# A masked cross-attention in a two-layer model kernel: the exponential of three of eight head pairs read from the scores' PSUM bank, with the negative row maximum as its bias

**Trace summary.** The page is one execution under the profiler, slowest core; times in us unless marked ns, Lnnn a source line. Parts: engine busy times, 40 slices in busy tenths (PEclk is TensorE's granted clock), DMA queues, the critical chain, the costliest instruction groups (busy, mean ns, idle before and its releaser), DMA issues. The chain is left out here.

```text
span 1484.1 us, 42826 instructions
## 1 busy us (share of the span) xinstructions
PE 1240.8 (84%) x18024; PEld 929.4 (63%) x18024; DVE 971.4 (65%) x2158; ACT 757.3 (51%) x1459; POOL 491.0 (33%) x463
## 2 busy tenths in 40 slices
PE   2999757766795799879975899999999997799998
PEld 2888622222564577657744677777777776666665
DVE  1999678999797699747734455555555553266666
ACT  1676567774496577656674334444344441222222
POOL 2556435675113365434420132332423322000000
PEclk9999968999799699979998899999999997699999
DMA  7000000000000000000020000000000000000001
GB/s 233 16 16 16 2 12 0 1 0 1 0 1 1 24 18 20 2 2 2 2 57 1 2 4 3 4 3 4 3 4 4 3 3 3 12 17 17 22 17 39
DMA packets 21502, 21.95 MB, mean 15 GB/s; under 512 B 2960, under 2 KB 20032, under 8 KB 20928
## 3 DMA queue, kind: packets, MB, share of 16 engines
q1 hardware_dynamic: 19872, 18.65, 4.3%
q10 hardware_dynamic: 1440, 0.57, 0.1%
HBM read 16.53 MB, written 2.10 MB: 13 GB/s over the span
## 5 line engine op out<-in xcount | busy, mean ns | idle before, releaser
L1912 DVE TENSOR_TENSOR m_masked<-m_lower,all_pack_cst 128x1024 f32<-128x1024 f32 x64 | 78.1, 1221 | 93.1 <-PE m_lower L1699 93.1
L2078 PE MATMUL s_up<-s_xT,s_expert_weights 128*128 128x512 f32 x272 | 131.1, 606 | 0.0
L1826 POOL TENSOR_TENSOR m_q_factors<-all_pack_cst,m_c 128x512 f32<-128x512 f32 x16 | 16.8, 1049 | 305.1 <-DVE m_c L1889 305.1
L973 PE MATMUL b_y_bank<-b_states_c,all_pack_cst 128*128 128x512 f32 x128 | 77.5, 706 | 44.7 <-DVE b_states_c L927 43.3
L2051 ACT ACTIVATE s_gates<-s_up,s_expert_weights 128x512 f32<-128x512 f32 x68 | 46.7, 687 | 132.3 <-PE s_up L2078 132.3
L1791 ACT ACTIVATE m_inverse_T<-m_change 128x512 f32<-128x512 f32 x64 | 38.2, 597 | 120.4 <-PE m_change L1687 120.4
L733 POOL TENSOR_TENSOR b_inverse_u<-b_inverse,b_sqrt_delta_x 128x512 f32<-128x512 f32 x64 | 79.6, 1272 | 48.5 <-ACT b_inverse L802 47.5
L2158 DVE SCALAR_TENSOR_TENSOR s_gated<-s_up,s_expert_weights,s_gates 128x512 f32<-128x512 f32 x68 | 51.0, 750 | 62.7 <-ACT s_gates L2051 62.5
L2105 PEld LDWEIGHTS s_down<-s_down_weights,s_gated 128*128 128x128 f32 x544 | 71.4, 191 | 32.9 <-issue 31.3
L1636 PE MATMUL m_front<-m_hT,all_pack_w_e 128*128 128x128 f32 x512 | 83.1, 307 | 1.8 <-DVE m_q_products L1900 1.2
L1699 PE MATMUL m_lower<-m_inverse,m_k_products 32*128 32x64 f32 x2048 | 74.0, 280 | 11.4 <-ACT m_outT L1798 6.3
(11 more groups left out here) (422 smaller groups left out, 3310.5 us busy)
## 6 DMA issues: line engine op xcount, KB each, us to landing
s_expert_weights<-in_experts_dram SPq DMA_DIRECT2D x17, 193.5 KB, 2.4
all_pack_w_e<-in_w_e_dram SPq DMA_DIRECT2D x1, 2056.0 KB, 17.6
a_context<-in_ctxT_dram SPq DMA_DIRECT2D x16, 128.0 KB, 2.2
dc_context<-in_ctxT_dram SPq DMA_DIRECT2D x16, 128.0 KB, 2.2
all_pack_w_d<-in_w_d_dram SPq DMA_DIRECT2D x1, 1408.0 KB, 14.0
all_pack_w_c<-in_w_c_dram SPq DMA_DIRECT2D x1, 1026.0 KB, 10.2
turned_rows<-all_x_tiles SPq DMA_DIRECT2D x4, 256.0 KB, 3.0
all_residual_tiles<-turned_rows SPq DMA_DIRECT2D x4, 256.0 KB, 4.7
```

What stands on the lines that cost most here:

```text
L973: pe.matmul(yp[:, s // NSTATE % 2, :], k.c["ident"], hc[:, s % 4, :], start=False, stop=s % NSTATE == NSTATE - 1).then_inc(added, 1)
L1912: dve.tensor_tensor(Ym[:, :, :, :], Yp[:, :, 0:256].rearrange("p q (g n) -> p q g n", n=64), k.c[f"lvl{l}"].unsqueeze(1).unsqueeze(1).to_b ...
L2078: mm = pe.matmul(up[:, c % 2, h, :], w[p % 2]["fc1"][:, h * F1:(h + 1) * F1], xT[:, chunk(c)], start=True, stop=True)
```

**Timings so far.**

- median of 3 runs: 1488.07 us (1482.72 to 1495.39)
- profiled execution: time, span: 1485.92 us, 1484.1 us
- whole span busy: PE, DVE, ACT, POOL: 84%, 65%, 51%, 33%
- stage dc: first scores to last turned probabilities: about 495 to 628 us of the span
- within dc, 566 to 582 us (16 us): busy PE, DVE, ACT, POOL: 14.95, 15.73, 12.77, 9.51 us

**Computes.**

```python
def _mha(x, ctx, mask, qw, qb, kw, kb, vw, vb):        # H = 16 heads, D = 128
    q = _split_heads(x @ qw + qb)
    k = _split_heads(ctx @ kw + kb)
    v = _split_heads(ctx @ vw + vb)
    scores = jnp.einsum('bqhd,bkhd->bhqk', q, k) / np.sqrt(D // H).astype(np.float32)
    if mask is not None:
        scores = scores + mask
    probs = jax.nn.softmax(scores, axis=-1)
    out = jnp.einsum('bhqk,bkhd->bqhd', probs, v)
    return out.reshape(x.shape[0], x.shape[1], D)
...
def _L1_xattn_ref(input_tensor, ctx_tensor, ctx_attn_mask, ...):
    ca = _mha(input_tensor, ctx_tensor, ctx_attn_mask, cq_w, cq_b, ck_w, ck_b, cv_w, cv_b)
    x = _self_output(ca, input_tensor, co_w, co_b, co_g, co_be)
...
    x = x + _L0_xattn_ref(_layernorm(x, axis=-1), ctx_1024, mask, ...)   # stage "a"
    x = x + _L0_attn_ref(...)                                            # scan
    x = x + _L0_ffn_ref(...)                                             # experts
    x = x + _L1_xattn_ref(_layernorm(x, axis=-1), ctx_1024, mask, ...)   # stages "dc", "ds", feed-forward
    x = x + _L1_attn_ref(...)                                            # fast-weight memory
    x = x + _L1_ffn_ref(...)                                             # shared experts
```

**Change tried.** It acts in stage dc alone (masked, one tap), in half 1 alone. VectorE's subtraction L1 covers five of eight pairs; for the other three, ScalarE first makes the negative of their row maxima (a copy with scale -1), then runs three exponentials of 128 x 128 from PSUM with that as bias, and then the exponential of the remaining five pairs in place in SBUF. Two semaphores are new: TensorE's mask matmuls of the next tile wait until ScalarE has read the scores, and VectorE's next maximum of half 1 waits for the negative copy. The row sums, the normalisation and all else stay.

```diff
--- before.py
+++ after.py
@@ -296,6 +296,8 @@
     NB = NPAIR // PB
     NHALF = 2 // PB
     HB = NB // NHALF
+    OWN = 3 if mask_terms is not None and taps == 1 else 0
+    FEW = NPAIR - OWN
     first = affine is None and taps == KS
     sem = lambda name: k.sem(f"{st}_{name}")
     with ExitStack() as ctx:
@@ -312,6 +314,7 @@
         pr = sb("probs", [P, 2, 2, NPAIR, NK])
         prT = sb("probsT", [P, 2, NB, P])
         mx, sm, rd = sb("row_max", [P, 2, NPAIR]), sb("row_sum", [P, 2, NPAIR]), sb("row_recip", [P, 2, NPAIR])
+        low = sb("minus_max", [P, NPAIR])
         aT = sb("attendedT", [P, 2, 2, P])
         bias_rows = sb("bias_rows", [P, P])
         std = sb("std", [P, NT])
@@ -349,6 +352,7 @@
             sem(n) for n in ("s_done", "max_ready", "sc_left", "e_ready", "sum_made", "recip_ready", "p_ready"))
         t_done, t0_ready, t1_ready, o_done, aT_ready = (sem(n) for n in ("t_done", "t0_ready", "t1_ready", "o_done", "aT_ready"))
         out_done, sum_ready, biased = sem("out_done"), sem("sum_ready"), sem("biased")
+        low_ready, sc_read = sem("low_ready"), sem("sc_read")
         loaded = lambda i: (ctx_ready[i % 3], 16 * (i // 3) + 16)
         block = ctx.enter_context(nc.Block())
 
@@ -440,6 +444,17 @@
 
             def exp(b):
                 def step(i, j):
+                    if b and OWN:
+                        act.wait_ge(max_ready, 2 * i + 2)
+                        act.activation(low[:, FEW:], mx[:, 1, FEW:], ACT.Copy, scale=-1.0).then_inc(low_ready, 1)
+                        act.wait_ge(low_ready, i + 1)
+                        reused(act, t_done, 2 * NHALF * (i - 1))
+                        act.wait_ge(sc_left, 2 * i + 2)
+                        for a in range(FEW, NPAIR):
+                            ins = act.activation(pr[:, j, 1, a, :], scores_of(1)[:, a, :], ACT.Exp, bias=low[:, a:a + 1])
+                        ins.then_inc(sc_read, 1)
+                        act.activation(pr[:, j, 1, 0:FEW, :], pr[:, j, 1, 0:FEW, :], ACT.Exp).then_inc(e_ready, 1)
+                        return
                     act.wait_ge(sc_left, 2 * i + b + 1)
                     act.activation(pr[:, j, b, :, :], pr[:, j, b, :, :], ACT.Exp).then_inc(e_ready, 1)
                 return step
@@ -476,6 +491,8 @@
             def highest(b):
                 def step(i, j):
                     dve.wait_ge(s_done, i + 1)
+                    if b and OWN:
+                        reused(dve, low_ready, i)
                     dve.tensor_reduce(mx[:, b, :], scores_of(b), AX.X, ALU.max).then_inc(max_ready, 1)
                 return step
 
@@ -483,8 +500,9 @@
                 def step(i, j):
                     dve.wait_ge(max_ready, 2 * i + b + 1)
                     reused(dve, t_done, 2 * NHALF * (i - 2) + NHALF * (b + 1))
-                    dve.tensor_tensor(pr[:, j, b, :, :], scores_of(b), mx[:, b, :].unsqueeze(2).to_broadcast([P, NPAIR, NK]),
-                                      ALU.subtract).then_inc(sc_left, 1)
+                    some = slice(0, FEW if b else NPAIR)
+                    dve.tensor_tensor(pr[:, j, b, some, :], scores_of(b)[:, some, :],
+                                      mx[:, b, some].unsqueeze(2).to_broadcast([P, FEW if b else NPAIR, NK]), ALU.subtract).then_inc(sc_left, 1)
                 return step
 
             def sums(b):
@@ -574,6 +592,8 @@
 
 
                 reused(pe, sc_left, 2 * i)
+                if OWN:
+                    reused(pe, sc_read, i)
                 for r in range(4):
                     row = slice(32 * r, 32 * r + MASK_ROWS)
                     pe.matmul(sc[:, r, :].rearrange("p (a n) -> p a n", a=2), k.ones3[row, :],
```

**Estimate beforehand.** VectorE paced dc at 7.81 us a period until a loop through ScalarE overtook it: 7.39 + 0.62 = 8.01 us. Over about 15 periods, +0.20 each gave +3 us: likeliest 1491 us, 8 in 10 between 1484 and 1499.

**Effect.** Run time went up by 0.52%.

| | before | changed |
|---|---|---|
| median | 1487.92 us (1482.72 to 1499.88, 20 runs) | 1498.59 us (1485.13 to 1513.89, 20 runs) |
| ratio to before | | 1.0052, 95% interval 1.0031 to 1.0074 |
| profiled execution: time, span | 1485.92, 1484.1 us | 1496.89, 1495.1 us |
| period of dc, over twelve steady tiles | 7.81 us | 8.13 us |
| dc, first row maximum to the first one of the next stage | 149.3 us | 156.7 us |

A forecast was written before the change was run, and what follows sets the result against it.

The forecast's parts named there:

- a loop through ScalarE: In stage dc, a second loop without the shortened subtraction: 7.39 + 0.62 = 8.01 us a period against 7.81.
- VectorE's order: In stage dc, VectorE's own work, nearly gapless at 7.81 us a period; the shorter subtraction would allow about 7.4 us.
- the new link: ScalarE's lengthened work on half 1, the loop's last part: 1.68 instead of 1.06 us, 0.62 more.
- The path of the rest of the loop: Half 1 sums, half 0 subtraction and exponential, probability copies, key copy, half 1 exponential: about 7.39 us before the change.
- about 15 periods at +0.20: VectorE waiting at the sums of half 1 in stage dc, 0.20 us a period: +3 us in all.
- TensorE's wait until ScalarE has read the bank: Ahead of TensorE's mask matmuls: they wait longer, by tenths, behind the same delay.
- strongest way to the other side: Short exponentials overlap or negative copy hides: ScalarE's half 1 work costs 0.1 us more, period about 7.5, kernel about 1483.5 us.

**Why the prediction came out as it did.**

Main cause of the loss of 7.7 us: the change puts 0.67 us more on ScalarE's part of half 1 (1.73 instead of 1.06 us), and that part lies in a loop of which everything else takes 6.40 us, so a period takes 8.13 us instead of 7.81. That accounts for about half of the loss; the first periods and the end of the stage make up the rest. The shortened subtraction does not lie on the loop, so VectorE's 0.41 us only turn into waiting. Four kernels show it, with one remainder (the period less ScalarE's part, here called the link: from the start of the negative copy, or where another engine makes it of the first short exponential, to the end of the last exponential):

| what ScalarE's link is made of | link | period | remainder |
|---|---|---|---|
| negative copy moved to GpSimd | 1.50 us | 7.89 us | 6.39 us |
| the change | 1.73 us | 8.13 us | 6.40 us |
| the change with VectorE's full subtraction | 1.84 us | 8.24 us | 6.40 us |
| ScalarE's part split the same way but read from SBUF, VectorE's full subtraction, no wait of TensorE (the split alone) | 1.95 us | 8.35 us | 6.40 us |

The first two rows differ in the link alone, by 0.23 us, and so do their periods, by 0.24. In the last two, 0.11 us of the link is waiting for VectorE's full subtraction. The kernel before, with 1.06 us, would by the same remainder need only 7.46 us for the loop (an estimate from these rows); there VectorE's own work, 7.81 us, set the pace. The change thus passes from one limit to the other: above a link of about 7.81 - 6.40 = 1.41 us it loses, by the same estimate.

Point by point:

- The prediction said that the time would end above and not below, because a loop through ScalarE overtakes VectorE's order. That was right. VectorE waits 0.58 us a period ahead of the sums of half 1, released by the five-pair exponential, while its subtraction fell from 1.22 to 0.81 us.
- The price of the new link came out close: estimated 1.68 us, measured 1.73. The parts: negative copy and the wait for it 0.23 (estimate 0.22, for which the prediction gave no row), three short exponentials 0.76 to the start of the next instruction (0.75), the one of 640 columns 0.74 (0.71). The 0.75 does not follow from the figures that it was worked out from: three times 0.37 less 0.1 is 0.81, which would have made the link 1.74 us. The Trainium skill, "ScalarE: Activation LUTs", section "What ACT_TABLE_LOAD costs", gives an activation with a pointer bias as about 280 ns + 0.833 ns per column, with an overlap of some 93 ns back to back; at 128 columns that makes 387 ns, an estimate from the page's figures. The trace agrees for a source in SBUF (386 ns in the kernel with the split alone); from the scores' bank it was 367 ns. Three of these in a row took 0.88 us, so each overlapped the next by about 0.11 us.
- The path of the rest of the loop was wrong. The prediction led it from the subtraction of half 0 through the exponential of half 0 and the copies of the turned probabilities to the key copy, 8.01 us in all. In the trace those copies are done at 577.16 and the key copy starts only at 577.28, when TensorE's key matmuls are. The matmuls had waited 0.41 us for VectorE's addition of the projection, which shares the output bank with them and comes after both maxima. By that path the period is 8.13 us: +0.32 instead of +0.20. The prediction's own path would have given about 7.9 us (an estimate: 8.13 less the 0.12 us that ScalarE stood idle ahead of the key copy and the 0.1 by which its instructions overlap back to back), so even the forecast +0.20 was partly luck.
- The sum was too small: +3 us forecast, +7.7 measured (4.6 to 11.0). The step that failed is "about 15 periods at +0.20", which priced only the steady state, and that too low. Twelve steady periods cost 3.8 us. The first periods cost another 1.4 us. 15 periods at the measured +0.32 would make 4.8 of these 5.2 us, but 1.3 of the first periods' 1.4 us fall on a single one: there the longer link counts in full (0.7 us), as VectorE had been waiting for the exponential in that period before the change already, and TensorE's wait adds to it (next point). The end, for which the sum had no term, cost 2.1 us, with TensorE longer at 1.2 GHz (mean granted clock 0.72 against 0.82); more than half of it, 1.2 us, falls on the preparation of the next stage. Two profiles of each kernel agree on all three within 0.1 us. Together 7.4 us, close to the 7.7 measured. The measured median, 1498.59 us, was still inside the range of 1484 to 1499 us, at its upper edge. It was inside because the range allowed for the spread of the runs, and not because the sum was near.
- TensorE's wait until ScalarE has read the bank was named as a smaller cost. It exists (0.31 us ahead of the mask matmuls in a steady period), but is not what counts there: with that wait removed and ScalarE's part kept long, the kernel took 8.35 us a period and 1.0107 (1.0058 to 1.0156) of the time before. In one of the first periods, which begins with TensorE at 1.2 GHz, the mask matmuls stood still for 1.07 us instead of 0.40, and there it did count: VectorE's next maximum came about 0.55 us later, and the period took 9.56 us instead of 8.28. With ScalarE's part long and no such wait it took 8.61.
- The prediction's strongest way to the other side was a link only 0.1 us longer and 1483.5 us. A kernel with VectorE's saving alone shows what lay in that direction. With the negative copy and the three short exponentials left out, so that those pairs are not computed, it took 0.997 of the time before (0.9938 to 1.0001), with dc 4.6 us shorter. That bounds what the change could have brought, and it is not the full 0.41 us a period, because TensorE's scores then came last in every other period (7.42 and 7.68 us in turn).

Left open: why the end of the stage keeps TensorE at 1.2 GHz longer. It did in the changed kernel and in the one with the copy on GpSimd (35.3 us at 0.72 both), and with the split alone (34.5 us at 0.70), and did not in the one with the full subtraction (33.2 us at 0.82, like the kernel before). With VectorE's saving alone the end took 32.4 us at 0.78. These kernels differ in when the last transposes fall, but no run isolates it. So the 2.1 us go with the changed kernel, while it is not shown that the longer link causes them.

**What to carry to other kernels.**

An engine that is busy 98% of a stage may set the pace by a small margin only: here a loop through another engine needed just 0.35 us a period less (an estimate, 7.81 less 7.46). Before moving work off it, follow each wait of the receiving engine once round, every arm of it: bank reuse (here the addition that frees the output bank for the keys) counts as much as the data. The loop's remainder plus the new link is the new period, and the work taken away counts only if it lies on that loop. Cutting one ScalarE instruction into several costs a start for each: here 1024 columns in four pieces and a three-column copy took 1.73 us instead of 1.06. A short pipeline of 16 tiles also pays at its two ends, here 3.5 us against 3.8 in the twelve steady periods.

**What was not expected of the hardware.**

ScalarE's 128-column exponential with a bias took 367 ns from PSUM and 386 ns from SBUF, so three of them 0.88 and 0.99 us. TensorE's granted clock was 1.00 in all steady periods of every kernel here. At the end of the stage TensorE stands still for 2.5 us while it waits for the normalised probabilities, in the kernel before as in the changed one, and around the end of this pause the granted clock falls to 0.50 (1.2 GHz) for a while. But the fall comes at different points. In the kernel before the clock was still 1.00 in the two microseconds ahead of the next eight transposes, and fell when they were nearly done (they took 1.19 us). In the changed kernel its mean was 0.73 in the 2 us around their start, so it fell during the pause, and they took 1.97 us. The projection's eight matmuls after them took 2.08 us in both, against 1.16 in the steady state, and the changed kernel's next eight transposes 1.90 us against 1.37. A pause of 2.9 us, with the full subtraction given back, was followed by transposes of 1.27 us: a longer pause did not bring an earlier fall.
